# Attention blocks taken in pairs on TensorE, with three slots for queries, keys and values

## The edit

The order on TensorE becomes: scores of blocks i + 2 and i + 3, then value products of blocks i and i + 1, with nothing between these two. PT holds four blocks. Queries, keys and values have three slots, the load of group g + 2 is issued in turn g, and the values' transfer has a semaphore of its own, on which the first `pv` of a turn waits. Buffers of the first and second feed-forward layers are laid out otherwise in SBUF.

```diff
+SLOT = 3
+DEPTH = 4
...
     walk2 = []
-    for i in range(1, NQ + next1):
-        walk2 += [("scores2", i, 0), ("scores2", i, 1), ("pv", i - 1)]
-        if i == MAX0 and next1:
+    for i in range(0, NQ, 2):
+        if i + 2 < NQ or next1:
+            walk2 += [("scores2", i + 2, 0), ("scores2", i + 2, 1), ("scores2", i + 3, 0), ("scores2", i + 3, 1)]
+        walk2 += [("pv", i), ("pv", i + 1)]
+        if i == MAX0 - 1 and next1:
             walk2.append(("maxrows", 1, 0))
-    walk2 += [("pv", NQ - 1)] * (not next1)
...
-    read, probs = [900, 1800], {0: 2500}
+    read, probs = [900, 1800], {0: 0, 1: 2500}
...
-        if units < len(walk1) and not early and (not walk2 or ring[-RING] <= t or ready > ring[-RING]):
+        paired = walk2 and out and out[-1][0] == "pv" and step[0] == "pv"
+        if units < len(walk1) and not early and not paired and (not walk2 or ring[-RING] <= t or ready > ring[-RING]):
...
-            PT = sb("PT", [P, 2 * GH, CW], F32, r)
+            PT = sb("PT", [P, DEPTH * GH, CW], F32, r)
...
-        stack_in = [Tally(sem(f"stack_in{g}"), 0, 16 * 19) for g in range(GROUPS)]
+        v_in = [Tally(sem(f"v_in{g}"), 0, 16) for g in range(SLOT)]
+        stack_in = [Tally(sem(f"stack_in{g}"), 0, 16 * 18) for g in range(SLOT)]
...
-        masked, pv_done = Tally(sem("masked")), Tally(sem("pv_done"), 2)
+        masked, pv_done = Tally(sem("masked")), Tally(sem("pv_done"), DEPTH)
...
-                sp.dma_start(Vg[g][:, :, :], v_dram[b, g, :, :, :]).then_inc(done, 16)
+                sp.dma_start(Vg[i_slot][:, :, :], v_dram[b, g, :, :, :]).then_inc(v_in[i_slot].sem, 16)
...
-                    if not (last and g > 0):
-                        if not first(G):
-                            sp.wait_ge(pv_done.sem, pv_done.after(G * NQ - 1))
-                        load(*after_groups(b, g, 3))
+                    if G and not (last and g > 1):
+                        sp.wait_ge(pv_done.sem, pv_done.after(G * NQ - 1))
+                        load(*after_groups(b, g, 2))
...
-                    act.wait_ge(pv_done.sem, pv_done.after(G * NQ + i - 2))
+                    act.wait_ge(pv_done.sem, pv_done.after(G * NQ + i - DEPTH))
...
+                if i == 0:
+                    pe.wait_ge(v_in[G % SLOT].sem, v_in[G % SLOT].after(G // SLOT))
...
-                                     PT[:, (i % 2) * GH + h, 0:w], start=i in FIRST_QUAD, stop=i in LAST_QUAD)
+                                     PT[:, (i % DEPTH) * GH + h, 0:w], start=i in FIRST_QUAD, stop=i in LAST_QUAD)
...
-            scores2(0, 0, 0, 0)
-            scores2(0, 0, 0, 1)
+            for i in range(2):
+                scores2(0, 0, i, 0)
+                scores2(0, 0, i, 1)
```

More of the change, by code:

```diff
@@ L289, in build @@
         g_loc = sb("g_loc", [P, 1])
+        den = sb("den", [P, HEADS * S // P])
         with ExitStack() as att:
@@ L308, in build @@
             va = sb("va", [P, VA, HEADS, VW], F32, att)
+            silu = sb("silu", [P, 2, CW], F32, att)
+            gT = pair("gT", [P, FK, CW], att)
             nrm = pair("nrm", [P, DK, MEM], att)
@@ L323, in build, with slot @@
             coef = sb("coef", [P, BT, MEM], F32, att)
-            silu = sb("silu", [P, 2, CW], F32, att)
-            gT = pair("gT", [P, FK, CW], att)
         with ExitStack() as r:
[L328 to L336, removed]
+            Q, K, Vg = ([None] * SLOT for _ in range(3))
+            def slot(i):
+                Q[i] = sb(f"Q{i}", [P, 2, GH, CW], BF16, r)
+                K[i] = sb(f"K{i}", [P, GH, S], BF16, r)
+                Vg[i] = sb(f"Vg{i}", [P, BT, GH * VW], F32, r)
+            with ExitStack() as f2:
+                gated2 = sb("gated2", [P, 2, CW], F32, f2)
+            slot(2)
             Osb = sb("Osb", [P, 2, CW], F32, r)
-            den = sb("den", [P, HEADS * S // P], F32, r)
+            PT = sb("PT", [P, DEPTH * GH, CW], F32, r)
             with ExitStack() as f2:
@@ L341, in build @@
                 o_in = sb("o_in", [P, 2, DK, CW], F32, f2)
-                gated2 = sb("gated2", [P, 2, CW], F32, f2)
             slot(1)
-            PT = sb("PT", [P, 2 * GH, CW], F32, r)
             slot(0)
@@ L424, in build @@
         am_step = sem("am_step")
-        stack_in = [Tally(sem(f"stack_in{g}"), 0, 16 * 19) for g in range(GROUPS)]
-        k_ones = [sem(f"k_ones{g}") for g in range(GROUPS)]
+        v_in = [Tally(sem(f"v_in{g}"), 0, 16) for g in range(SLOT)]
+        stack_in = [Tally(sem(f"stack_in{g}"), 0, 16 * 18) for g in range(SLOT)]
+        k_ones = [sem(f"k_ones{g}") for g in range(SLOT)]
         ones_ok, ones_out = sem("ones_ok"), sem("ones_out")
@@ L701, in max_rows @@
                 eng.wait_ge(done.sem, done.after(2 * G + i))
-                dst = Q[g][PARTS + s:PARTS + s + 1, i, :, :].rearrange("o h (t q) -> o (h t) q", q=P)
+                dst = Q[G % SLOT][PARTS + s:PARTS + s + 1, i, :, :].rearrange("o h (t q) -> o (h t) q", q=P)
                 eng.dma_start(dst, mx_part[s][:, i, :]).then_inc(mrow_in[i].sem, 16)
@@ L772, in load @@
             def load(b, g):
-                done = stack_in[g].sem
+                i_slot = (b * GROUPS + g) % SLOT
+                done = stack_in[i_slot].sem
                 def rows_of(parts, s, t0, n):
@@ L782, in load @@
                     for qc in range(2):
-                        sp.dma_start(Q[g][rows, qc, :, :], rows_of(q_parts, Q_ROWS[i], qc * CW, CW)).then_inc(done, 16)
-                    sp.dma_start(K[g][rows, :, :], rows_of(k_parts, K_ROWS[i], 0, S)).then_inc(done, 16)
-                sp.dma_start(Vg[g][:, :, :], v_dram[b, g, :, :, :]).then_inc(done, 16)
+                        sp.dma_start(Q[i_slot][rows, qc, :, :], rows_of(q_parts, Q_ROWS[i], qc * CW, CW)).then_inc(done, 16)
+                    sp.dma_start(K[i_slot][rows, :, :], rows_of(k_parts, K_ROWS[i], 0, S)).then_inc(done, 16)
+                sp.dma_start(Vg[i_slot][:, :, :], v_dram[b, g, :, :, :]).then_inc(v_in[i_slot].sem, 16)
             sp.wait_ge(ones_out, 16 * (ROWS - PARTS))
@@ L873, in _ @@
             ones_rows(2)
-            ones_rows(3)
             for b in range(B):
@@ L971, in causal @@
                     pool.wait_ge(p_done.sem, p_done.after((G * NQ + i) * 2 + pair))
-                    h0 = (i % 2) * GH + 2 * pair
+                    h0 = (i % DEPTH) * GH + 2 * pair
                     diag = PT[:, h0:h0 + 2, 0:P]
@@ L992, in _ @@
                     core_maxrows(0, *a, ring_done(0, n))
-            causal(0, 0, 0)
-            causal(0, 0, 1)
+            for i in range(2):
+                causal(0, i, 0)
+                causal(0, i, 1)
             for b in range(B):
@@ L1176, in _ @@
             act.wait_ge(am_done.sem, am_done.after(2 * B * BT - 1))
-            exps(0, 0, 0)
-            exps(0, 0, 1)
+            for i in range(2):
+                exps(0, i, 0)
+                exps(0, i, 1)
             for b in range(B):
@@ L1664, in scores1 @@
                 qt, h0, nh, kt, nk, _ = UNITS[u]
+                i, turn = (b * GROUPS + g) % SLOT, (b * GROUPS + g) // SLOT
                 if u == 0:
-                    pe.wait_ge(stack_in[g].sem, stack_in[g].after(b))
+                    pe.wait_ge(stack_in[i].sem, stack_in[i].after(turn))
                 diag = kt == qt
@@ L1672, in scores1 @@
                     last = pe.matmul(s[:, j * nk * P:(j + 1) * nk * P],
-                                     Q[g][0:PARTS, qt // CT, h0 + j, qt % CT * P:(qt % CT + 1) * P],
-                                     K[g][0:PARTS, h0 + j, kt * P:(kt + nk) * P], start=not diag,
+                                     Q[i][0:PARTS, qt // CT, h0 + j, qt % CT * P:(qt % CT + 1) * P],
+                                     K[i][0:PARTS, h0 + j, kt * P:(kt + nk) * P], start=not diag,
                                      stop=not diag or j == nh - 1)
@@ L1684, in scores2 @@
                 if i % NQ == 0 and pair == 0:
-                    pe.wait_ge(k_ones[g], 16)
+                    pe.wait_ge(k_ones[G % SLOT], 16)
                 if i % NQ in FIRST_QUAD and pair == 0:
@@ L1690, in scores2 @@
                     h = 2 * pair + j
-                    last = pe.matmul(big[pair][:, j * CW:j * CW + w], K[g][0:ROWS, h, kb * P:(kb + 1) * P],
-                                     Q[g][0:ROWS, qc, h, CW - w:CW], start=True, stop=True)
+                    last = pe.matmul(big[pair][:, j * CW:j * CW + w], K[G % SLOT][0:ROWS, h, kb * P:(kb + 1) * P],
+                                     Q[G % SLOT][0:ROWS, qc, h, CW - w:CW], start=True, stop=True)
                 last.then_inc(st_ready.sem, 1)
@@ L1705, in pv @@
                 for h in range(GH):
-                    last = pe.matmul(bank[2][h * VW:(h + 1) * VW, CW - w:CW], Vg[g][:, kb, h * VW:(h + 1) * VW],
-                                     PT[:, (i % 2) * GH + h, 0:w], start=i in FIRST_QUAD, stop=i in LAST_QUAD)
```

(2 more changed lines are left out.)

## The program it belongs to

```python
def _layernorm(x): ...                     # over the last axis
def _ffn(x, wg, wu, wd):                   # 256 -> 1024 -> 256
    return (silu(x @ wg.T) * (x @ wu.T)) @ wd.T

def _attn(x, w_q, w_k, w_v, w_o, gate, memories, memory_norms):
    q, k, v = x @ w_q.T, x @ w_k.T, x @ w_v.T
    mem_out = _retrieve(q, memories, memory_norms)      # elu(q) + 1 against 4 memories
    # 16 heads of 16 columns
    scores = einsum('bhqd,bhkd->bhqk', qh, kh) * 16 ** -0.5
    scores = where(causal, scores, -1e9)
    local = einsum('bhqk,bhkd->bhqd', softmax(scores), vh)
    g = sigmoid(gate)
    return (g * mem_out + (1 - g) * local) @ w_o.T

x = x + 0.5 * _ffn(_layernorm(x), ...)
x = x + _attn(_layernorm(x), ...)
x = x + 0.5 * _ffn(_layernorm(x), ...)
```

## Baseline

| | before |
|---|---|
| median of three runs | 1287.4 us |
| the profiled execution's own time | 1288.55 us |
| its span | 1286.8 us |
| mean granted TensorE clock | 0.988 |
| TensorE busy | 1235.9 us (96%) |
| VectorE busy | 800.6 us (62%) |
| ScalarE busy | 603.5 us (47%) |
| GpSimd busy | 384.1 us (30%) |
| `scores1`, L1672, bfloat16 matmuls | 200.5 us, 1280 of them |
| `scores2`, L1691, bfloat16 matmuls | 189.0 us, 768 of them |
| value products, L1706, float32, 1536 records | 164.5 us |
| row maxima on VectorE, L1395 | 364.2 us, 576 of them |
| exponentials on ScalarE, L1155 | 298.2 us, 384 of them |

### Its profile

One profiled execution on the slowest core, in us unless ns is written; L12 is line 12 of the kernel. 1 busy time (PEld: TensorE's weight loads), 2 busy tenths in 40 slices (PEclk: granted clock), 3 DMA queues, 4 the chain that ended last, 5 costly groups with the idle time before them and its releaser, 6 DMA issues. The chain is left out here.

```text
span 1286.8 us, 21622 instructions
## 1 busy us (share of the span) xinstructions
PE 1235.9 (96%) x8055; PEld 868.1 (67%) x8104; DVE 800.6 (62%) x1528; ACT 603.5 (47%) x938; POOL 384.1 (30%) x557
## 2 busy tenths in 40 slices
PE   6999999999999978999999999999987999999998
PEld 5888888888888756344444444444433998889997
DVE  6665555655555468788888888888852444444441
ACT  5363442525153330466666766667665233332222
POOL 2243423424231420222223222222222233322223
PEclk9999999999999989799999999999999999999999
DMA  8020211102020454955556665555011111111100
GB/s 295 1 66 23 77 34 50 62 22 82 1 82 9 105 124 62 140 85 84 84 98 107 97 102 105 84 84 86 28 51 53 50 36 46 41 39 41 50 17 17
DMA packets 85872, 87.41 MB, mean 68 GB/s; under 512 B 16380, under 2 KB 68604, under 8 KB 85500
## 3 DMA queue, kind: packets, MB, share of 16 engines
q1 hardware_dynamic: 85576, 86.01, 31.1%
q10 hardware_dynamic: 192, 0.02, 0.0%
HBM read 51.75 MB, written 33.84 MB: 67 GB/s over the span
## 5 line engine op out<-in xcount | busy, mean ns | idle before, releaser
L1395 DVE TENSOR_REDUCE part_mx<-bank 128x1 f32<-128x512 f32 (+2 forms) x576 | 364.2, 685 | 62.8 <-PE bank L1672 60.5
L1155 ACT ACTIVATE PT<-big 128x1024 f32<-128x1024 f32 (+3 forms) x384 | 298.2, 810 | 189.3 <-PE big L1691 188.6
L560 ACT ACTIVATE silu<-big 128x512 f32<-128x512 f32 x128 | 76.8, 600 | 282.8 <-PE big L502 265.7
L1672 PE MATMUL bank<-K,Q 96*128 96x128 bf16 (+2 forms) x1280 | 200.5, 266 | 8.2 <-DVE part_mx L1395 2.9
L975 POOL TENSOR_SCALAR_AFFINE_SELECT PT<-PT 128x256 f32<-128x256 f32 x256 | 104.3, 411 | 312.0 <-ACT PT L1155 308.6
L1691 PE MATMUL big<-Q,K 99*128 99x512 bf16 (+3 forms) x768 | 189.0, 330 | 5.5 <-ACT PT L1155 3.8
L1672 PEld LDWEIGHTS bank<-K,Q 96*128 96x128 bf16 x1280 | 101.9, 98 | 112.8 <-DVE part_mx L1395 55.4
L1706 PE MATMUL bank<-PT,Vg 128*32 128x512 f32 (+3 forms) x1536 | 164.5, 500 | 1.9 <-ACT PT L1155 1.3
L524 PE MATMUL bank<-wd_h,gT_h 128*128 128x256 f32 x512 | 148.4, 290 | 7.0 <-POOL gT_l L647 6.9
L647 POOL TENSOR_TENSOR gT_l<-silu,gT_h 128x512 fp32r<-128x512 f32 x64 | 84.7, 1324 | 206.3 <-ACT gT_h L566 206.2
L524 PE MATMUL bank<-wd_h,gT_l 128*128 128x256 f32 x512 | 145.2, 284 | 0.0
(11 more groups left out here) (207 smaller groups left out, 1979.9 us busy)
## 6 DMA issues: line engine op xcount, KB each, us to landing
Q<-q_parts SPq DMA_DIRECT2D x192, 64.0 KB, 4.8
K<-k_parts SPq DMA_DIRECT2D x96, 128.0 KB, 5.3
v_groups<-va SPq DMA_DIRECT2D x32, 256.0 KB, 2.4
Vg<-v_groups SPq DMA_DIRECT2D x16, 512.0 KB, 7.8
o_groups<-Osb SPq DMA_DIRECT2D x32, 256.0 KB, 2.4
X<-in_x SPq DMA_DIRECT2D x8, 512.0 KB, 9.3
o_in<-o_groups SPq DMA_DIRECT2D x128, 32.0 KB, 1.8
o_in<-o_sums SPq DMA_DIRECT2D x128, 32.0 KB, 1.8
```

Of the source, the lines that this page charges most:

```text
L560: act.activation(silu[:, j % 2, :], half(j % 2), ACT.Silu).then_inc(f.silu_done.sem, 1)
L1155: act.activation(PT[:, h0:h0 + 2, 0:w], st[:, :, 0:w], ACT.Exp, scale=SCALE).then_inc(p_done.sem, 1)
L1395: dve.tensor_reduce(part_mx[:, g % 2, col:col + (nh - 1) * CT + 1:CT, slot], s, AX.X, ALU.max).then_inc(ring_free.sem, 1)
L1672: last = pe.matmul(s[:, j * nk * P:(j + 1) * nk * P], Q[g][0:PARTS, qt // CT, h0 + j, qt % CT * P:(qt % CT + 1) * P], K[g][0:PARTS, h0 + j ...
```

## On the chip

The kernel now needs 2.1% more time.

The changed kernel takes 1315.47 us (median of four runs, 1313.87 to 1318.45) against 1288.31 us before: ratio 1.021, 95% interval 1.0189 to 1.0231. It is slower by 27 us, where 17 us faster was forecast.

A forecast was written before the change was run, and what follows sets the result against it. TensorE was taken to bound the attention stage. From 1287.4 us, 24 us of saved switches came off and 7 us of new waiting were added, giving 1270 us, range 1261 to 1283.

The forecast's parts named there:

- TensorE sets the time of the stage: Attention stage: TensorE, busy 49.72 of 50.00 us, sets the time, which changes only by its work or new waits on it.
- One side-by-side pair saves 0.25 us, 24 us in all: TensorE: 96 of 192 switches between scores and value products disappear; each pair saves 0.25 us, 24 us at most.
- Three slots are enough: Query, key and value loads: landing 16 us into a turn of about 33 us, before their first score at about 24 us.
- The score phase fits, 0.1 us of waiting in a wide round and 6 to 8 us in all: Four score blocks over two PSUM buffers: 2.94 us needed, 2.86 us of TensorE work; waits, including VectorE's buffers, 6 to 8 us.
- The strongest way to the other side: Attention rounds: starved VectorE, scores waiting on exponentials, 0.4 us in 96 rounds, 38 us against 24 saved: 1301 us; slower 0.08.

## Looking back

### Why the prediction was wrong

The main cause of the measured outcome: in pairs TensorE waits about 2.7 us in each turn of the attention stage (one batch and four heads, 16 turns in all), where it waited for nothing, and this is nearly twice the 1.4 us that the pairs save. With the old order put back and all other parts of the change kept, the kernel took 1288.61 us and a turn 28.56 us, as before (1288.31 us; 28.57 us). With exponentials and row maxima halved, and TensorE's instructions and their order untouched, a paired turn fell from 29.88 to 27.63 us, while an unpaired one with the same cuts only fell from 28.57 to 28.38 us. Halved alone, the exponentials gave back 0.95 us a turn and the row maxima 0.78 us, so both waits count.

- **TensorE sets the time of the stage: right before the change, and that is why waits counted in full.** It was busy 49.72 of 50 us at a granted clock of 1.00. After the change it is busy 47.26 of 50 us, clock still 1.00.
- **One side-by-side pair saves 0.25 us, 24 us in all: right within a tenth.** Two blocks of 512 columns take 1.86 us from start to the next scores, where 2.08 us were needed; by the starts of all matmuls, value products with their way in and out fell from 10.56 to 9.16 us a turn, 16 x 1.40 = 22 us. The Trainium skill, page "TensorEngine Tiling (Array Packing)", section "Key Properties", says that a change of tiling mode drains the engine; the trace agrees, as scores use all 128 columns of the array and value products 32-column tiles, and beyond streaming the way into value products costs 0.10 us and the way out 0.15 us. These places also go from bfloat16 to float32 and back, and no run separates the two.
- **Three slots are enough: right,** though the turn was taken as 33 us and is 28.57 us. No wait for the load shows, and the run with all of that kept and the pairing undone lost nothing.
- **The score phase fits, 0.1 us of waiting in a wide round and 6 to 8 us in all: this is the step that failed.** A round is the scores of two blocks followed by a pair of value products, six rounds to a turn; a wide one has blocks of 512 columns. The waiting was 2.7 us a turn, 43 us over 16 turns, and with the longer turns named below some 48 us (22 us saved and still 25 us slower). I compared two sums, 2.94 us that the phase must last and 2.86 us of work for TensorE, as if that work could be put anywhere. The trace after shows three things that were missing from it; no run changes one of the three alone.
  - The hop. I took 0.06 us from the last score to the exponential. TensorE's scores that started at 611.93 us streamed for 0.43 us, and ScalarE began at 612.63 us: 0.27 us. The trace before had it too: scores begun at 661.17 us, exponential at 661.88 us, 0.28 us after their last column. The way back is 0.05 to 0.06 us at its shortest in both traces, as assumed. With the longer hop a wide phase lasts 0.44 + 0.27 + 1.94 + 0.06 + 0.44 = 3.15 us, against 2.86 us of work.
  - VectorE's beat. The five units that should fill the phase (a unit is 512 columns of scores for the row maxima) need a free bank of three, and VectorE frees one per 0.61 us (six row maxima on end in 3.68 us). In a pair of value products, 1.86 us, it takes what stands in the three banks and then has nothing: it idled 56.1 us from 600 to 870 us where it had idled 35.5 us. At the next scores all engines start empty together, and TensorE soon stands before three full banks.
  - The rounds that aren't wide. Narrower scores leave TensorE less to do while ScalarE is still on its way. At 596.24 us TensorE began four scores of 384 columns; the first exponential of them began at 596.83 us and took 0.75 us, and one unit was all that stood beside them. The next scores began at 597.69 us, after the longest gap of the turn, 0.59 us.

Timelines of TensorE, ScalarE and VectorE after the change, for these three:

```profile
596.24 0.81 PE L1698 MATMUL big<-Q,K 99*128 99x384 bf16 x4
596.89 0.38 PE L1679 MATMUL bank<-K,Q 96*128 96x512 bf16 x1
...
611.93 0.60 PE L1698 MATMUL big<-Q,K 99*128 99x512 bf16 x2
```

```profile
596.83 1.51 ACT L1160 ACTIVATE PT<-big 128x768 f32<-128x768 f32 x2 [0.65 <-PE big L1698]
```

```profile
601.60 3.68 DVE L1401 TENSOR_REDUCE part_mx<-bank 128x2 f32<-128x512 f32 x6 [1.16 <-PE bank L1679]
```

- **The strongest way to the other side, VectorE starved and the scores waiting for the exponentials, 0.4 us in each of 96 rounds, 38 us: this came true in the main,** at 2.71 / 6 = 0.45 us a round, about half of it recorded as waits for ScalarE and half as waits for VectorE. The time came out above its 1301 us, as the saving was smaller and some turns and the kernel's end lost more. Slower had a chance of 8 in 100. It needed only that the 0.1 us of waiting be worked out with the hops that the trace already showed.

Two smaller losses belong to the same cause. In one turn of four VectorE also takes a reciprocal of 0.94 us. Before, that turn took 28.56 us like the others; in pairs it takes 30.69 us and not 29.88 us, as VectorE's slack no longer covers it. Turns beside it take 30.11 or 30.41 us, for which no run names the cause. Timelines of VectorE and of TensorE in such a turn after the change:

```profile
678.16 0.94 DVE L598 RECIPROCAL den<-den 128x128 f32<-128x128 f32 x1
```

```profile
679.71 0.39 PE L1679 MATMUL bank<-K,Q 96*128 96x512 bf16 x1 [1.16 <-DVE part_mx L1401]
```

And from the 15th to the 16th turn, with few units of row-maximum scores left to fill with, the time rose from 27.98 to 31.74 us. TensorE's recorded waits for exponentials over the last 90 us of the stage rose from 4.7 us (3.4 ahead of scores, 1.3 ahead of value products) to 7.2 us.

What the runs leave open is how much of the 2.7 us another order of pairs could win back. One other layout of the units, by measured durations, gave 29.18 us a turn and 1304.51 us; a third score buffer, beside the kernel's two of 1024 columns and its four PSUM banks of 512, wasn't tried.

### What to carry to other kernels

Where one engine is busy all the time and feeds others through two or three buffers, an even order can be worth more than few changes of mode, as it was here: grouping its work saved 1.4 us of changes a turn, but the engines it feeds were first flooded and then starved, and the refills came back as 2.7 us of waits on the full engine. Before grouping, lay one round out on a line with the hops of the trace in it (last streamed column to first cycle of the reader, and back) and with each buffer's beat; a comparison of sums says only whether the round could fit. And judge by the pitch of the repeating turn: here two kernels of equal total time, 1271.4 and 1271.2 us (exponentials and row maxima halved, in pairs and singly), differed by 0.75 us in their plain turns, with the opposite difference at the end.

### What the runs showed that I had not expected

- Waits in the profile are too small where matmuls end them: in the kernel after, 1.4 us a turn stood in the view of waits, 2.65 us in the gaps between starts. The recorded 0.38 us of a 512-column matmul overlaps the next one by 0.16 us.
- The two waits hide each other. Halved alone, ScalarE's exponentials gave back 0.95 us a turn and VectorE's row maxima 0.78 us; together 2.25 us.
- The steadiness: in the kernel before, 13 turns between the second and the fifteenth have the same pitch to 0.01 us, 28.56 or 28.57 us, so that a tenth of a microsecond in a turn can be read from a single profile.
